# A graph network's first layer split into three parts between look-ups on TensorE

**Trace summary.** The page is one execution under the profiler, slowest core; times in us unless marked ns, Lnnn a source line. Parts: engine busy times, 40 slices in busy tenths (PEclk is TensorE's granted clock), DMA queues, the critical chain, the costliest instruction groups (busy, mean ns, idle before and its releaser), DMA issues.

```text
span 3215.8 us, 57262 instructions
## 1 busy us (share of the span) xinstructions
PE 3090.3 (96%) x19980; PEld 2285.8 (71%) x19980; DVE 2209.2 (69%) x2471; ACT 2181.8 (68%) x2555; POOL 2385.9 (74%) x2523
## 2 busy tenths in 40 slices
PE   7999599999999999999999999999999898999996
PEld 4776477777777777777777777777677676677775
DVE  6221477777777777777777777777677675777766
ACT  4334477777777777777677776777777575777774
POOL 6737777777777777777777777777777777777776
PEclk9999799999999999999999999999999999999998
DMA  8891133333333333333333333333332332333323
GB/s 265 301 356 29 53 102 99 98 95 97 99 100 99 100 100 99 99 94 99 95 99 101 101 100 89 99 99 99 97 101 73 106 98 75 102 99 101 97 65 63
DMA packets 202819, 349.18 MB, mean 109 GB/s; under 512 B 73726, under 2 KB 124133, under 8 KB 202559
## 3 DMA queue, kind: packets, MB, share of 16 engines
q1 hardware_dynamic: 119064, 302.51, 27.6%
q0 software_dynamic: 80448, 41.33, 9.4%
q10 hardware_dynamic: 3172, 4.00, 0.5%
HBM read 228.98 MB, written 118.67 MB: 108 GB/s over the span
## 4 chain that ended last, share of the span: by engine, by line
PE 81%; DMA 8%; POOL 4%; SPq 3%; issue 3%; DVE 1%; POOLq 0%; DVEq 0%
PE ps_rows L909 67%; DMA first_rows<-hid 5%; PE ps_layers L924 3%; PE ps_layers L939 3%; PE ps_layers L977 3%; POOL first_rows L687 3%; PE ps_layers L928 3%; DMA picks<-picks_dram 3%; PE ps_layers L934 2%; POOL src_in L641 2%; DMA first_rows<-start_rows 0%; SPq L436 0%; SPq L442 0%; DVE onehot L1216 0%; SPq L528 0%
## 5 line engine op out<-in xcount | busy, mean ns | idle before, releaser
L641 POOL DMA_INDIRECT src_in<-h_dram,src_ix x2269 | 2143.4, 945 | 691.5 <-issue 631.1
L909 PE MATMUL ps_rows<-onehot,table 128*128 128x512 f32 x10100 | 2361.0, 393 | 25.3 <-DVE onehot L1216 25.3
L909 PEld LDWEIGHTS ps_rows<-onehot,table 128*128 128x128 f32 x10100 | 1887.7, 188 | 514.0 <-issue 109.4
L824 ACT ACTIVATE onehot<-distance 128x1024 fp32r<-128x1024 bf16 x909 | 905.3, 1049 | 718.4 <-PE ps_rows L909 718.4
L819 ACT ACTIVATE distance<-picks,below_column 128x1024 bf16<-128x1024 int16 x909 | 983.8, 1136 | 83.0 <-DMA picks<-picks_dram 83.0
L1216 DVE SCALAR_TENSOR_TENSOR onehot<-picks,column,ps_layers 128x1024 fp32r<-128x1024 int16 x404 | 507.9, 1278 | 380.6 <-PE ps_rows L909 358.0
L1266 DVE STREAM_TRANSPOSE ps_layers<-rows_in 128x512 f32<-128x512 f32 x202 | 133.3, 705 | 266.4 <-ACT hid L810 208.5
L1271 DVE TENSOR_TENSOR_SCAN dst_t<-mask_in,dst_t,ps_layers 128x512 f32<-128x512 bf16 (+1 forms) x198 | 250.5, 1265 | 7.3
L1284 DVE TENSOR_TENSOR_SCAN max_t<-mask_in,max_t,ps_layers 128x512 f32<-128x512 bf16 x196 | 248.8, 1269 | 6.2 <-issue 1.7
L810 ACT ACTIVATE hid<-ps_layers,b_col 128x512 f32<-128x512 f32 (+1 forms) x404 | 238.3, 666 | 21.6 <-PE ps_layers L957 12.1
L1234 DVE SCALAR_TENSOR_TENSOR picked_rows<-picks,fold,ps_rows 128x512 f32<-128x512 int16 x202 | 141.9, 744 | 113.3 <-PE ps_rows L909 113.3
(11 more groups left out here) (142 smaller groups left out, 1056.7 us busy)
## 6 DMA issues: line engine op xcount, KB each, us to landing
picks<-picks_dram SPq DMA_DIRECT2D x101, 512.0 KB, 10.9
first_rows<-hid SPq DMA_DIRECT2D x100, 500.0 KB, 4.0
rows_in<-in_edge_attr_dram SPq DMA_DIRECT2D x96, 512.0 KB
rows_in<-first_rows SPq DMA_DIRECT2D x96, 512.0 KB
run_max<-rows_in SPq DMA_DIRECT2D x96, 512.0 KB
src_in<-h_dram,src_ix POOLq DMA_INDIRECT x2269
mask_in<-mask_dram SPq DMA_DIRECT2D x96, 256.0 KB
run_max<-hid SPq DMA_DIRECT2D x4, 2500.0 KB, 18.5
```

The lines of the kernel that those rows point to most:

```text
L641: pool.indirect_dma_start(out=src_in[:, slot, g, r, :], out_offset=None, in_=rows[:, :], in_offset=bass.IndirectOffsetOnAxis(ap=src_ix[:, ...
L824: nc.scalar.activation(onehot[:, RING_AT[c] + BY_DVE[c] + k, :, :].rearrange("p g w -> p (g w)"), distance[:, k, :], ACT.Relu, bias=1.0, s ...
L909: mm = nc.tensor.matmul(ps_rows[g][side][:, 0:WIDE], table[:, i * SIDES + side, part, :], onehot[:, RING_AT[c] + t, g, :], start=(i + part ...
```

**Old kernel.**

- median of 3 runs (lowest, highest): 3224.53 us (3223.9, 3225.23)
- the profiled execution, its span: 3217.59 us, 3215.8 us
- PE (TensorE matmul) busy: 3090.3 us, 96%
- DVE (VectorE), ACT (ScalarE), POOL (GpSimd) busy: 2209.2, 2181.8, 2385.9 us
- look-up matmuls (L909): 10100, 393 ns each, 2361.0 us busy
- DVE one-hots (L1216): 404, 1278 ns each
- granted TensorE clock, mean: 0.983 of full speed

**Reference program.**

```python
# x: 12500 x 32; src, dst: 400000 (sorted by dst); edge_attr: 400000 x 32
h = maximum(layernorm(x), 0)
e_feat = concatenate([h[src], h[dst], edge_attr], axis=-1)      # 400000 x 96
v = relu(e_feat @ W1 + b1) @ W2 + b2                            # 64 hidden, 32 out
out = x + maximum(segment_max(v, dst, 12500), h)
```

**Change tried.** Layer one of pair j + 1 begins in pair j: its edge products stand ahead of the last chunk of the look-up, its dst rows behind that chunk's first tile. Only its sources stand between the end of that look-up and the next one. VectorE's two tiles move from chunk zero to chunk one, and it makes them behind `turn_edges`, not ahead of `mask_rows`; ScalarE makes all four tiles of chunk zero and one of chunk one. The waits that guard layer one's sums are in `sums_free`, ahead of the edges.

```diff
-BY_DVE = [2, 0, 1, 1]
+BY_DVE = [0, 2, 1, 1]
...
-            def layer_one(j, slot, ahead=True, short=False):
-                wait(pe, max_scanned, j * 2)
-                pe.wait_ge(onehot_made, j * DVE_ALL + (2 * DVE_ALL + 1 if ahead else (PAIRS - j) * DVE_ALL))
+            def sums_free(j, ahead=True, last=False):
+                wait(pe, max_scanned, j * 2 - 2 if last else j * 2)
+                pe.wait_ge(onehot_made, j * DVE_ALL + 2 * DVE_ALL if ahead else PAIRS * DVE_ALL)
                 pe.wait_ge(side_found, j + 2 if ahead else PAIRS)
                 pe.wait_ge(dst_filled, j * 2 + 2 if ahead else PAIRS * 2)
+            def edges(j, slot, mini=False):
                 pe.wait_ge(ea_turned, j * 2 + 2)
...
+            def targets(j, slot, mini=False):
...
+            def sources(j, slot, short=False):
                 pe.wait_ge(src_turned, j * 2 + 2)
...
-            def pair(j, slot, short=False, mini=False):
+            def pair(j, slot, short=False, mini=False, next_mini=False, ahead=True):
                 if mini:
-                    layer_one_mini(j, slot, True)
+                    sources_mini(j, slot)
                 else:
-                    layer_one(j, slot, True, short)
+                    sources(j, slot, short)
                 look_up(j + 2, slot, 0)
...
-                for c in range(1, CHUNKS):
+                for c in range(1, CHUNKS - 1):
                     look_up(j + 2, slot, c)
+                sums_free(j + 1, ahead)
+                edges(j + 1, 1 - slot, next_mini)
+                look_up(j + 2, slot, CHUNKS - 1, range(0, 1))
+                targets(j + 1, 1 - slot, next_mini)
+                look_up(j + 2, slot, CHUNKS - 1, range(1, CHUNK[-1]))
...
# VectorE's pair
-                dve.wait_ge(picks_loaded[slot], of_slot * D + 2 * D)
-                one_hot(j + 2, slot, 0)
                 mask_rows(j + 1, 1 - slot)
                 turn_edges(j + 1, 1 - slot, of_next * D + D)
+                dve.wait_ge(picks_loaded[slot], of_slot * D + 2 * D)
+                dve.wait_ge(hid_made, j * A + A)
+                one_hot(j + 2, slot, 1)
+                dve.wait_ge(onehot_made, j * DVE_ALL + 2 * DVE_ALL + 1)
                 fill_dst(j + 1, 1 - slot, of_next * D + D, of_next * D + D, j + 1)
                 one_hot(j + 2, slot, 2)
                 find_max(j, slot, stored)
```

More of the change, by code:

```diff
@@ L894, in _, with look_up @@
             pe.wait_ge(table_step, 2 + SIDES * FOLD + PARTS)
-            def look_up(j, slot, c):
+            def look_up(j, slot, c, tiles=None):
                 if c == 0:
                     wait(pe, rows_masked, j * MASKS)
-                if BY_DVE[c]:
-                    pe.wait_ge(onehot_made, j * DVE_ALL + (DVE_AT[c] + 1))
-                for t in range(CHUNK[c]):
+                for t in range(CHUNK[c]) if tiles is None else tiles:
+                    if BY_DVE[c] and t == 0:
+                        pe.wait_ge(onehot_made, j * DVE_ALL + (DVE_AT[c] + 1))
                     if t == BY_DVE[c]:
@@ L912, in look_up @@
                     mm.then_inc(tiles_used, 1)
-            def layer_one(j, slot, ahead=True, short=False):
-                wait(pe, max_scanned, j * 2)
-                pe.wait_ge(onehot_made, j * DVE_ALL + (2 * DVE_ALL + 1 if ahead else (PAIRS - j) * DVE_ALL))
+            def sums_free(j, ahead=True, last=False):
+                wait(pe, max_scanned, j * 2 - 2 if last else j * 2)
+                pe.wait_ge(onehot_made, j * DVE_ALL + 2 * DVE_ALL if ahead else PAIRS * DVE_ALL)
                 pe.wait_ge(side_found, j + 2 if ahead else PAIRS)
                 pe.wait_ge(dst_filled, j * 2 + 2 if ahead else PAIRS * 2)
+            def edges(j, slot, mini=False):
                 pe.wait_ge(ea_turned, j * 2 + 2)
-                for g in range(2):
+                columns = MINI if mini else BLK
+                for g in range(1 if mini else 2):
                     for a in range(A):
-                        nc.tensor.matmul(ps_hid[a][g * HID:(g + 1) * HID, :], w_edge[chunk(a), :], ea_t[chunk(a), slot, g, :],
+                        nc.tensor.matmul(ps_hid[a][g * HID:(g + 1) * HID, 0:columns], w_edge[chunk(a), :], ea_t[chunk(a), slot, g, 0:columns],
                                          start=True, stop=False)
-                for g in range(2):
+            def targets(j, slot, mini=False):
+                columns = MINI if mini else BLK
+                for g in range(1 if mini else 2):
                     for a in range(A):
-                        nc.tensor.matmul(ps_hid[a][g * HID:(g + 1) * HID, :], w_dst[chunk(a), :], dst_t[chunk(a), slot, g, :],
+                        nc.tensor.matmul(ps_hid[a][g * HID:(g + 1) * HID, 0:columns], w_dst[chunk(a), :], dst_t[chunk(a), slot, g, 0:columns],
                                          start=False, stop=False)
+            def sources(j, slot, short=False):
                 pe.wait_ge(src_turned, j * 2 + 2)
@@ L941, in layer_one, with sources_mini @@
                     mm.then_inc(hid_summed, 1)
[L944 to L953, removed]
+            def sources_mini(j, slot):
                 pe.wait_ge(rows_masked, j * MASKS + MASKS)
@@ L996, in _ @@
                     look_up(j, j, c)
+            sums_free(0)
+            edges(0, 0)
+            targets(0, 0)
             for j in range(2):
@@ L1002, in _ @@
             for j in range(SHORT_AT, PAIRS - 2):
-                pair(j, j % 2, short=j == SHORT_AT, mini=j > SHORT_AT)
+                pair(j, j % 2, short=j == SHORT_AT, mini=j > SHORT_AT, next_mini=True, ahead=j + 3 < PAIRS)
             for j in range(PAIRS - 2, PAIRS):
-                layer_one_mini(j, j % 2, False, j == PAIRS - 1)
+                if j == PAIRS - 1:
+                    sums_free(j, False, True)
+                    edges(j, j % 2, True)
+                    targets(j, j % 2, True)
+                sources_mini(j, j % 2)
                 layer_two_mini(j, ps_rows[j % 2], True)
@@ L1397, in tail_pair @@
                 slot = j % 2
-                dve.wait_ge(picks_loaded[slot], (j // 2 + 2) * D)
-                one_hot(j + 2, slot, 0)
                 mask_rows(j + 1, 1 - slot)
                 turn_edges(j + 1, 1 - slot, moved_up_to(j + 1))
+                dve.wait_ge(picks_loaded[slot], (j // 2 + 2) * D)
+                dve.wait_ge(hid_made, j * A + A)
+                one_hot(j + 2, slot, 1)
+                dve.wait_ge(onehot_made, j * DVE_ALL + 2 * DVE_ALL + 1)
                 fill_dst(j + 1, 1 - slot, moved_up_to(j + 1), ((j + 1) // 2 + 1) * D, j + 1, columns_of(j + 1), columns_of(j))
```

**After the run.** New time over old: 1.0211, so slower.

The changed kernel takes 3291.59 us (median of 8 runs, 3290.25 to 3293.68), beside 3224.19 us for the kernel before on the same chip: a ratio of 1.0211, 95% interval 1.02 to 1.0222. It is 67 us slower.

A forecast was written before the change was run, and what follows sets the result against it. TensorE was taken to bound the kernel at some 27.7 us per pair, so only waits could change. 3224.5 us + 58 (0.6 us over 97 pairs) - 24 (six waits removed) = 3259 us, range 3230 to 3285 us.

The forecast's parts named there:

- The wait for masking: Between two look-ups, TensorE waits until VectorE has masked the looked-up rows: 0.32 to 0.70 us lost per pair.
- The switches: Extra switches between the two kinds of matmul on TensorE: held, together with the masking wait, within 0.6 us per pair.
- The saving: Layer one no longer waits for VectorE's two tiles of chunk zero: six waits of about 4 us, -24 us.
- The way to the other side: Masking fits the sources' time or the look-up restarts almost at once: 0.1 us lost per pair, 3211 us; faster: chance 0.16.

**Why the prediction was wrong in size.**

The change made the kernel 67 us slower, 3291.6 instead of 3224.2 us. The forecast was 3259 us, slower, with 3285 us as the upper end: the right side, and too little.

The main cause is that layer one in three pieces costs TensorE 1.2 us in each pair of blocks. Of it 0.83 us are two more switches from look-up matmuls to layer one and back, and 0.37 us are the wait for VectorE to mask the looked-up rows. With layer one put back in one piece, VectorE's half of the change kept, the pair took 27.73 us instead of 28.93 us and the kernel 3224.1 us. With the edges alone ahead of the last chunk there was no wait, and the pair took 28.15 us: one switch is 0.42 us. With edges and dst rows together ahead of it, leaving only the sources between two look-ups, it took 28.52 us: the wait is 0.37 us. The second split on top gave 28.93 us: the second switch is 0.41 us. Over the first 95 pairs these steps are 41 + 39 + 39 us, and the totals of the traces differ by 118 us once the few longer pairs are taken out. The second split, the dst rows alone between two look-up tiles, brings no semaphore wait of its own and costs as much as the first, so the waits that moved with the edges are not the price.

- **The wait for masking: right.** The prediction read from the trace that masking ends 2.12 us behind a look-up, that the sources fill only 1.80 us of that, and that TensorE would miss 0.32 to 0.70 us per pair. The trace of the changed kernel shows masking ending 2.12 us behind and 0.32 us of idle time in each pair; by the pair's length it is 0.37 us, near the lower end.
- **The switches: the step that failed.** The prediction held that, as all of TensorE's work stays, the change could act only through waits, and it put wait and switches together at 0.6 us per pair, 58 us in all. Beside the 0.37 us of the wait that left 0.23 us for two switches, and no row was given for it. They measured 0.83 us, and not as waits: TensorE's busy time grew from 3090.3 to 3161.2 us. The trace of before had a measure of both halves of this price:

```profile
1510.82 1.09 PE L977 MATMUL ps_layers<-hid,w_out 64*32 64x512 f32 x16
1511.84 15.72 PE L909 MATMUL ps_rows<-onehot,table 128*128 128x512 f32 x68
...
1528.40 1.06 PE L928 MATMUL ps_layers<-dst_t,w_dst 32*64 32x512 f32 x16
...
1538.54 1.09 PE L977 MATMUL ps_layers<-hid,w_out 64*32 64x512 f32 x16
```

Layer two already stood between two runs of look-ups: its 16 matmuls last from 1510.82 to 1511.84, 1.02 us, while 16 matmuls of the same 512 columns inside layer one, between two blocks of their own kind, took 0.86 us from start to start (the dst rows, 1528.40 to 1529.26). That is 0.16 us. The other half falls on the look-up. Its run of 68 matmuls took 15.65 us (1511.84 to 1527.49) and its run of 32 took 7.48 us (1531.06 to 1538.54), so 36 more cost 8.17 us, 0.227 us each, and every run costs 0.22 us besides. In the changed kernel and its variants the runs of 8, 12, 20 and 48 took 2.04, 2.94, 4.76 and 11.12 us, within 0.01 us of that. Estimated from these rows, a switch is 0.16 + 0.22 = 0.38 us, and two of them with the wait some 1.1 us per pair in place of 0.6 us.

The weight loads show how a switch looks in the trace. PEld's timeline in the changed kernel:

```profile
1571.46 0.19 PEld L909 LDWEIGHTS ps_rows<-onehot,table 128*128 128x128 f32 x1
1572.00 0.23 PEld L927 LDWEIGHTS ps_layers<-ea_t,w_edge 32*64 32x64 f32 x16 [0.35 <-issue]
1573.05 1.68 PEld L909 LDWEIGHTS ps_rows<-onehot,table 128*128 128x128 f32 x8 [0.81 <-issue]
...
1579.90 0.85 PEld L949 LDWEIGHTS ps_layers<-picked_rows,w_src 128*64 128x64 f32 x16 [0.60 <-issue]
```

and in the kernel before, inside layer one in one piece:

```profile
1527.49 0.23 PEld L924 LDWEIGHTS ps_layers<-ea_t,w_edge 32*64 32x64 f32 x16 [0.35 <-issue]
1527.97 0.18 PEld L928 LDWEIGHTS ps_layers<-dst_t,w_dst 32*64 32x64 f32 x8 [0.25 <-issue]
1528.40 0.18 PEld L928 LDWEIGHTS ps_layers<-dst_t,w_dst 32*64 32x64 f32 x8 [0.25 <-issue]
```

Between two blocks of the same shape the next weights load while the one before still runs: the dst rows' first load at 1527.97 stands ahead of their first matmul at 1528.40. At a switch the first load stands at the very time of the first matmul (1572.00 and 1572.01, then 1573.05 and 1573.05), so the rows show nothing loaded ahead across it, in either direction. The look-up uses 128 x 128 weights, layer one 32 x 64. Inside layer one, where the weights go from 32 x 64 to 128 x 64 and the number type stays, the first load stands at the first matmul too (1579.90 and 1579.90). The Trainium skill, in "TensorEngine Tiling (Array Packing)", section "Key Properties", says that "changing tiling mode (not just tile) drains the TensorE"; the trace agrees, with 0.42 us for the way there and back. That it is the drain, and not another step of the switch, is argued from these rows and was not tried by itself.

- **The saving: right that there was one, wrong in what it was.** The prediction took 24 us, six waits of layer one for VectorE at some 4 us each. In fact 50 us of longer pairs went away, and only 11.3 us of them stood where VectorE's loop of 14 pairs starts anew (three pairs, 2.7 to 4.5 us over, near those 4 us). The other three of the six waits stood in pairs in which masks and picks, the inputs of VectorE's scans and of the one-hots, came late, and these pairs were 38.6 us over, because SyncE's queue stood at the load of new gather indices until GpSimd's gathers had landed (109 us in 8 waits before). GpSimd starts a gather every 1.25 us, 24 to a pair, 30.0 us; TensorE at 27.73 us outran it. At 28.93 us per pair the lead lasts to the end, and the wait vanishes. It is the slower pair, not VectorE's new order, that gave back most of the 50 us: with layer one in one piece and VectorE's half kept, the waits at the loop turns went and those behind the gathers came in their place, 51.8 us, and the kernel took 3224.1 beside 3227.8 us. With the index load two pairs later as well, those stalls were gone too, 20 pairs near the end then took about 30.0 us each, and the kernel took 3215.2 us beside 3220.8 us.
- **The way to the other side** that the prediction named, a loss of only 0.1 us per pair, did not come about. It would not have reached its 3211 us by the six waits alone either: with layer one in one piece there was no loss per pair at all, and VectorE's half alone gave 3224.1 us.

The errors partly cancelled, which was luck. The 118 us that the pairs lost is twice the 58 us forecast, the 50 us given back is twice the 24 us, and the net was 67 instead of 34 us.

**What to carry to other kernels.**

A matmul group of another shape set into a run of large ones costs time on both sides of it, and most of it appears as busy time: compare the start-to-start time of one insertion that is already there with that of the same work inside a block of its own kind, add the fixed part that runs of different lengths around it show, and multiply before splitting a block. And ahead of any gain on the bounding engine, count the next engine's time for the same unit of work; here GpSimd needed 30.0 us for a pair that TensorE did in 27.73 us, so a wait taken away came back elsewhere, and a loss was partly paid back.

**What the runs showed that was not expected.**

- TensorE, 96% busy, was not the only bound. The last gather started between 3077 and 3085 us in every kernel, with pairs of 27.73 as of 28.93 us; GpSimd's timeline showed the second bound all along (0.94 us a gather and 0.30 us before the next).
- In the kernel before VectorE stood 5.4 to 6.2 us where its loop starts anew, every 14 pairs, and 1.5 us at the same place in other pairs. The Trainium skill, in "Runtime: NRT & Kernel Launch", section "Instruction fetch mechanics", says that a taken branch to code outside the current window stalls for a fetch. That would fit the spacing; no run here took the branch away.
- In the pairs that VectorE runs outside its loop, ahead of about 780 us and behind 2800 us, the changed kernel's pair is 29.08 instead of 28.93 us, and 28.68 instead of 28.52 us with edges and dst rows together ahead of the last chunk. With layer one in one piece it is 27.73 us in both. What makes masking some 0.15 us later there is open.
